# One predicated copy of both columns of a pair instead of one copy for each

**Trace summary.** One profiled execution on the slowest core, in us unless ns is written; L12 is line 12 of the kernel. 1 busy time (PEld: TensorE's weight loads), 2 busy tenths in 40 slices (PEclk: granted clock), 3 DMA queues, 4 the chain that ended last, 5 costly groups with the idle time before them and its releaser, 6 DMA issues.

```text
span 261.1 us, 2731 instructions
## 1 busy us (share of the span) xinstructions
PE 206.0 (79%) x824; PEld 155.6 (60%) x824; DVE 145.4 (56%) x220; ACT 106.8 (41%) x125; POOL 127.3 (49%) x98
## 2 busy tenths in 40 slices
PE   0393100236999899869979999999999999999994
PEld 0241000013767567538768888888888888888883
DVE  3963155899999999999997252122221222212211
ACT  3536343398979798997933011010110101101000
POOL 6319053789999999999870304330303303033000
PEclk9999999999999999999999999999999999999999
DMA  5652434783732343243000434322323123211111
GB/s 125 138 146 94 130 102 121 198 151 112 172 89 81 80 122 89 73 160 123 0 0 0 177 147 140 127 76 99 117 84 116 68 97 117 85 40 40 40 72 49
DMA packets 39769, 26.09 MB, mean 100 GB/s; under 512 B 19024, under 2 KB 35408, under 8 KB 39760
## 3 DMA queue, kind: packets, MB, share of 16 engines
q1 hardware_dynamic: 35536, 21.80, 28.8%
q10 hardware_dynamic: 4224, 4.19, 4.8%
HBM read 13.41 MB, written 8.39 MB: 83 GB/s over the span
## 4 chain that ended last, share of the span: by engine, by line
PE 46%; POOL 26%; SPq 14%; issue 6%; DMA 4%; ACT 1%; DVE 1%; POOLq 0%
PE acc L353 16%; PE acc L354 15%; PE acc L355 15%; SPq L190 10%; POOL quant L201 7%; POOL quant L199 7%; POOL wl L214 7%; POOL quant L208 4%; DMA xraw<-in_x_dram 4%; SPq L227 3%; POOL norm L776 2%; ACT masks L462 1%; SPq L255 1%; DVE out_sb L634 0%; SPq L234 0%
## 5 line engine op out<-in xcount | busy, mean ns | idle before, releaser
L353 PE MATMUL acc<-wh,xh 128*128 128x512 f32 x256 | 102.2, 399 | 6.5 <-POOL wl L214 3.7
L354 PE MATMUL acc<-wl,xh 128*128 128x512 f32 x256 | 100.2, 391 | 0.0
L355 PE MATMUL acc<-wh,xl 128*128 128x512 f32 x256 | 100.1, 391 | 0.0
L678 DVE COPY_PREDICATED quant<-masks,acc 128x512 f32<-128x512 int32 x112 | 72.3, 739 | 1.1 <-ACT masks L462 0.8
L780 POOL TENSOR_TENSOR xl<-xT,xh 128x1024 fp32r<-128x1024 f32 x12 | 28.7, 2388 | 85.7 <-ACT xh L446 85.7
L720 DVE COPY out_sb<-acc 128x512 f32<-128x512 f32 (+1 forms) x26 | 17.9, 690 | 89.0 <-PE acc L355 81.7
L462 ACT ACTIVATE masks<-norm,nthr 128x1024 f32<-128x1024 f32 x56 | 62.2, 1149 | 12.1 <-DVE quant L634 9.3
L353 PEld LDWEIGHTS acc<-wh,xh 128*128 128x128 f32 x256 | 48.4, 189 | 22.0 <-POOL wl L214 6.0
L355 PEld LDWEIGHTS acc<-wh,xl 128*128 128x128 f32 x256 | 48.4, 189 | 10.3
L354 PEld LDWEIGHTS acc<-wl,xh 128*128 128x128 f32 x256 | 48.4, 189 | 9.4
L446 ACT CAST xh<-xT 128x1024 fp32r<-128x1024 f32 x12 | 12.6, 1051 | 93.8 <-DVE xT L634 91.0
(11 more groups left out here) (67 smaller groups left out, 101.1 us busy)
## 6 DMA issues: line engine op xcount, KB each, us to landing
out_dram<-out_sb SPq DMA_DIRECT2D x30, 256.0 KB, 2.0
wraw<-in_L_cond_weight_dram SPq DMA_DIRECT2D x32, 128.0 KB, 4.4
quant<-lowest SPq DMA_DIRECT2D x8, 512.0 KB, 4.8
xraw<-in_x_dram ACTq DMA_DIRECT2D x32, 128.0 KB
xraw<-in_x_dram SPq DMA_DIRECT2D x24, 128.0 KB
masks<-in_x_dram SPq DMA_DIRECT2D x8, 128.0 KB
norm<-in_L_cond_lora_A_dram SPq DMA_DIRECT2D x2, 256.0 KB, 4.2
out_dram<-xT SPq DMA_DIRECT2D x2, 256.0 KB, 2.0
```

Source lines behind the costliest of these rows:

```text
L353: nc.tensor.matmul(acc[:, bank, :], hi, wh[:, q, :], start=first, stop=False)
L354: nc.tensor.matmul(acc[:, bank, :], hi, wl[:, q, :], start=False, stop=False)
L355: return nc.tensor.matmul(acc[:, bank, :], lo, wh[:, q, :], start=False, stop=last)
L678: nc.vector.copy_predicated(quant[:, p % CODES, c, :], masks[:, (TH * p + k) % MASKS, c, :].bitcast(I32), acc[:, BANK_C, k + 1:k + 2].to_b ...
```

**Starting point.**

| | us |
|---|---|
| median of 3 runs | 264.29 (264.25 to 264.31) |
| span of the profiled execution | 261.1 |
| TensorE matmul busy | 206.0 |
| VectorE busy | 145.4 |
| GpSimd busy | 127.3 |
| ScalarE busy | 106.8 |
| the 112 predicated copies | 72.3 |

**Computes.**

```python
lora_delta = lora_B @ lora_A * (LORA_ALPHA / LORA_RANK)
cb = codebook / jnp.clip(jnp.max(jnp.abs(codebook)), 1e-08)
scale = jnp.exp(scale_log)
wg = (weight + lora_delta).reshape(O, I // GROUP, GROUP)
normalized = wg / scale
thresholds = (cb[:-1] + cb[1:]) * 0.5
idx = jnp.searchsorted(thresholds, normalized, side='left')
quantized = cb[idx]
w = stop_gradient(quantized - normalized) + normalized
w_eff = (w * scale).reshape(O, I) + lora_delta
return x + x @ w_eff.T          # x: (8, 256, 1024), weight: (1024, 1024), float32
```

**Modification.** The two predicated copies of a threshold, one for each column, become one over both columns. Its wait is for the whole select before it, and it adds 2 to the semaphore at its end.

```diff
-                for c in range(PC):
-                    if k >= 1:
-
-                        dve.wait_ge(s_pick, PC * (TH * p + k - 1) + c + 1)
-                    nc.vector.copy_predicated(
-                        quant[:, p % CODES, c, :], masks[:, (TH * p + k) % MASKS, c, :].bitcast(I32),
-                        acc[:, BANK_C, k + 1:k + 2].to_broadcast([P, OH])).then_inc(s_pick, 1)
+                if k >= 1:
+
+                    dve.wait_ge(s_pick, PC * (TH * p + k))
+                nc.vector.copy_predicated(
+                    flat(quant[:, p % CODES, :, :]), flat(masks[:, (TH * p + k) % MASKS, :, :]).bitcast(I32),
+                    acc[:, BANK_C, k + 1:k + 2].to_broadcast([P, PC * OH])).then_inc(s_pick, PC)
```

**Predicted.** GpSimd was taken to set the pace, at about 11.8 us for a pair. 264.3 us plus 0.6 at the first pair and 0.6 over six later pairs gave 265.5 us, range 264.4 to 266.6.

**After the run.** Slower: a run takes 2.4% more time than it did.

The kernel became slower: 270.17 us (median of 4 runs, 270.1 to 270.39) against 264.27 us, a ratio of 1.0237 with a 95% interval of 1.0212 to 1.0262. The forecast was 265.5 us, with a range up to 266.6.

What follows compares the result with a forecast made beforehand.

Steps and rivals of the forecast that it cites:

- What a code costs on VectorE: VectorE's copies for one threshold: 1.30 us merged with the wait, against 1.28 us for two halves, about 0.02 us more.
- the 0.53: In a merged VectorE copy, us for the other 512 elements, if they stream as in 1024-element operations of 1.23 us.
- the dependent successor: On VectorE, a merged copy waiting for the copy right before it was to start 0.03 us after that one's end.
- Who sets the pace: Where the change acts, GpSimd, at about 11.8 us for a pair's two weight blocks; its later start moves the end one for one.
- The later release of column 0: GpSimd waits for both halves of the last code: 0.6 us at the first pair, 0.1 us for each of six pairs.

**Why the prediction was wrong.**

The direction was right and the size was not: 1.2 us were forecast and 5.9 us measured. The main cause is the wait for the copy right ahead. Put alone into the kernel before, with its copies of 512 elements kept, it made the kernel 1.66% slower (1.36 to 1.95), out of the 2.37% of the whole change. And where in four pairs every second merged copy went to a spare buffer, so that each waited for the copy two back (a kernel that leaves these overwrites out of its weights), the merged copies followed each other after about 1.25 us instead of 1.50.

- **What a code costs on VectorE: the step that failed.** For a code, that is the overwrite of both columns for one threshold, the prediction set 1.30 us for a merged copy against 1.28 for two halves, 0.02 us more. A merged copy that waits for the one right ahead starts 1.50 us after it, 0.22 more than two halves; this holds for five of a pair's seven codes, as the first copy of a pair waits for none and the transposition and the add lie ahead of another. Both terms were too small. The copy was to last 0.74 + 0.53 = 1.27 us and lasts 1.36 on average, 1.37 to 1.40 us in the chain: a further 512 elements take 0.62 us, nearly the 0.64 us at which the halves already followed each other, so merging saved almost nothing. No row gives the 0.53; half of the 1.23 us of the 1024-element steps, on which it was to rest, is 0.62. And the dependent successor was to start 0.03 us after its predecessor's end, as an add does behind the transposition; a copy starts 0.12 us after it, 0.05 of which the chain puts on the wait in VectorE's queue.
- **Where the old form hid its cost.** A half lasted 0.74 us and the next began 0.64 us after it, so 0.10 us of each lay under its successor. That was possible because consecutive halves wrote different columns and waited for the copy two back. One merged copy per code has only its own predecessor to wait for: 1.28 + 0.10 + 0.12 = 1.50 us, as measured. The Trainium skill ("Perfetto Trace Analysis", section "DVE / Act Engine Instruction") has a record end with the acknowledged write, and lets the next instruction fetch data already when the execution ends; the overlap of 0.10 us agrees with it. The Trainium skill ("VectorE: DVE Perf Modes", section "Rules for kernel authors") advises for chained operations to lower their number and not that of the semaphores. Here the measurement says otherwise: 56 copies take 75.5 us where 112 took 72.3. The Trainium skill ("VectorE: DVE Perf Modes", section "The DRAIN you can't avoid") reports eight copies to take the same time with a semaphore after each as with one after the last. In this case every copy has its semaphore in either kernel, and what counted was the copy that the next one waits for: with the same 112 copies, moving the wait from the copy two back to the copy right ahead raised a code from 1.28 to about 1.47 us.
- **Who sets the pace: not foreseen.** The prediction kept GpSimd as the pacemaker at 11.8 us for a pair. VectorE was so close to that (11.33 us for a pair where it waited for no mask) that 0.22 us for each of five codes, 1.1 us in all, made it the slower one. A pair now takes 12.6 us on VectorE: five spacings of 1.50, two of about 1.26, and 2.6 for the transposition and the add, which now lasts 1.45 instead of 1.23 us. GpSimd waits for it at each pair, 8.4 us in all. Five of the six steps between pairs grew by 0.6 to 0.9 us, 3.9 together.
- **The later release of column 0: about as counted.** Because GpSimd takes up column 0 only when both columns are done, 0.6 us were counted at the first pair and as much again later. Put alone into the kernel before, the late release cost 0.73 us at the first pair and 1.1 us (0.3 to 1.9) in the whole kernel; part of that goes with TensorE's clock, which fell below 0.999 in five of its ten runs and in none of the kernel before. On top of the slower VectorE it seems to cost more: with only the last code of each pair copied in two halves again, the merged kernel was 1.41% slower than the kernel before, instead of 2.37%. A shorter add on VectorE (1.23 instead of 1.45 us) is part of that gain, and how it divides was not tried.
- **A follow-on cost that no term covered.** In the profiled execution TensorE waited 2.01 us for a late weight block, and its granted clock then stood at 0.50 of full speed for some three microseconds. The scale product that ScalarE and then VectorE need came late, and one step between pairs took 14.34 instead of 12.6 us, 1.75 us more: VectorE stood idle for 0.9 us for want of a mask, and the add behind it lasted 2.05 instead of 1.45 us beside a GpSimd step. No run shows the merged kernel at its full clock throughout; of the four runs of the kernel with the spare buffer, the one at a granted clock of 1.00 took 265.89 us, the others, at 0.981 to 0.987, took 266.8 to 267.68. In sum: 1.36 at the first pair, 3.9 in five steps, 2.55 in the sixth, less 0.5 at the tail, where a last low part of 1.79 us became one of 1.29: 7.3 us of span.

Left open is why the gap behind a dependent copy is 0.12 us and behind the transposition 0.03 us.

**What to carry to other kernels.**

Before two instructions are merged, look at what each waits for: here two chains alternated on the engine, every wait was for work already done and the end of one instruction lay under the next (0.10 us), and merging turned them into one chain that stands still at each link (0.12 us). Compare the spacing of starts, not the durations: halves of 0.74 us at a spacing of 0.64 us had next to nothing to save. And where a second engine runs close behind the pacemaker (here 11.33 against 11.8 us for a pair), a forecast has to be worked out for it as the pacemaker too.

**What the runs showed that was not expected.**

- VectorE's add of two tiles and GpSimd's steps behave as if they took turns: the one that starts second ends late. The add takes 1.23 us; where a GpSimd step is running when it starts, it ends in all six traces no sooner than 1.07 us after that step's end (in the kernel after it lasts 1.43 to 1.45 us where a GpSimd step of 128x512 ends 0.35 to 0.37 us into it, and 2.05 us where one ends 0.97 us into it). A GpSimd add of 128x64 takes 0.32 us, but ends about 0.18 us after VectorE's add where it starts during that, and so takes 1.18 us. With only the last code of each pair copied in halves again, it was GpSimd's low part that started during the add, and it took 2.27 instead of 1.29 us.
- TensorE's granted clock fell from 1.00 to 0.50 behind a wait of 2.01 us in the kernel after; at the same place the kernel before waited 1.2 us and kept 1.00. A delay on VectorE so came back to VectorE by way of TensorE and ScalarE.
